# Attention stage: the preparing chain one chunk sooner, and each chunk's maxima products ahead of its attention products

## The diff under test

`LAG` is the number of chunks by which TensorE's maxima products trail its attention products. It goes from 1 to 0, and in every chunk the maxima products are now issued ahead of the attention products. The wait for the moved maxima rows stays directly ahead of the attention products. On all engines the steps of the preparing chain move one chunk sooner: the transposition of z and its reading, the two splittings by ScalarE, the square and the logarithm, and on VectorE `scale_heads`, `rotate`, `head_totals`, `centre` and `variance`. The other parts (`negated1`, `negated2`, `divide`, `attended`, `add_output`, the projection, `scale`) keep their chunks. No instruction is added or removed.

```diff
--- before.py
+++ after.py
@@ -555,7 +555,7 @@
     CH = 2
     NC = H * BT // CH
     RING = 8
-    LAG = 1
+    LAG = 0
     QUAD = 4
     VC = 32
     QKR = 2 * D + 1
@@ -911,14 +911,14 @@
 
             def step(i, u, attend, finish, maxima_, prepare, project_, scale_):
                 for c in range(NC + 2):
+                    if maxima_ and 0 <= c - LAG < NC:
+                        if (c - LAG) % (NC // 2) == 0:
+                            wait(pe, stacked[1 - u][(c - LAG) * 2 // NC], of_parity(i + 1, 1 - u, STACK_DMAS))
+                        maxima_chunk(i, 1 - u, c - LAG)
                     if attend and c % (NC // 2) == 0 and c < NC:
                         wait(pe, max_moved[u][c * 2 // NC], of_parity(i, u, PARTS))
                     if attend and c < NC:
                         attend_chunk(i, u, c)
-                    if maxima_ and 0 <= c - LAG < NC:
-                        if (c - LAG) % (NC // 2) == 0:
-                            wait(pe, stacked[1 - u][(c - LAG) * 2 // NC], of_parity(i + 1, 1 - u, STACK_DMAS))
-                        maxima_chunk(i, 1 - u, c - LAG)
                     if attend and c == 2:
                         wait(pe, v_ready, i + 1)
                     if attend and c >= 3 and c % 2 and c // 2 - 1 < NC // 2:
@@ -927,7 +927,7 @@
                         x_to_T(i + 3)
                     if attend and c == 2:
                         maxima_to_T(i, 1)
-                    if prepare and c == 3:
+                    if prepare and c == 2:
                         z_to_T(i + 2)
                     if project_ and c in (4, 6):
                         project(i + 3, c // 2 - 2)
@@ -996,13 +996,13 @@
                         negated2(i, 1)
                     if project_ and c in (4, 6):
                         projected(i + 3, 1 - u, c // 2 - 2)
-                    if prepare and c == 4:
+                    if prepare and c == 3:
                         b = i + 2
                         wait(act, zT_ready, b + 1)
                         wait(act, parts_stored[1 - u], of_parity(b - 1, 1 - u, 2))
                         act.activation(zpart[:, :, 0, :], zT[:, :].rearrange("p (s t) -> p s t", s=2), ACT.Copy
                                        ).then_inc(part1_ready, 1)
-                    if prepare and c == 6:
+                    if prepare and c == 5:
                         wait(act, rest_ready, i + 3)
                         act.activation(zpart[:, :, 1, :], zrest[:, :].rearrange("p (s t) -> p s t", s=2), ACT.Copy
                                        ).then_inc(part2_ready, 1)
@@ -1015,11 +1015,11 @@
                     if finish and c == 11:
                         wait(act, attT_psum, i)
                         act.activation(attT[:, :], bank[B_X][:, 0:BT * P], ACT.Copy).then_inc(attT_ready, 1)
-                    if project_ and c == 13:
+                    if project_ and c == 12:
                         wait(act, centred_ready, i + 4)
                         wait(act, rope_ready, i + 4)
                         act.activation(square[:, :, :], centred[:, :, :], ACT.Square).then_inc(square_ready, 1)
-                    if project_ and c == 15:
+                    if project_ and c == 14:
                         wait(act, spread_ready, i + 4)
                         act.activation(newton[:, :, :], spread[:, :, :], ACT.Ln).then_inc(ln_done, 1)
                         wait(act, ln_done, i + 4)
@@ -1176,7 +1176,7 @@
                 for c in range(NC):
                     if maxima_:
                         maxima_chunk(i, c)
-                    if prepare and c == 1:
+                    if prepare and c == 0:
                         scale_heads(i + 2)
                     if attend and c == 2:
                         negated1(i, 1)
@@ -1184,15 +1184,15 @@
                         scale(i + 4)
                     if finish and c in (6, 9):
                         divide(i - 1, c // 3 - 2)
-                    if project_ and c == 8:
+                    if project_ and c == 7:
                         rotate(i + 3, 1 - u)
                     if maxima_ and c == 9:
                         negated1(i + 1, 0)
+                    if project_ and c == 10:
+                        head_totals(i + 3)
                     if project_ and c == 11:
-                        head_totals(i + 3)
-                    if project_ and c == 12:
                         centre(i + 3)
-                    if project_ and c == 14:
+                    if project_ and c == 13:
                         variance(i + 3)
                     if finish and c == 15:
                         add_output(i - 1)
```

## The program it belongs to

```python
    b, c, dims = x.shape
    kv = _ln(x, kvn_w, kvn_b) @ kv_w + kv_b
    kv = kv.reshape(b, c, 2, HEAD, HD).transpose(2, 0, 3, 1, 4)
    k, v = (kv[0], kv[1])
    q = (_ln(x, qn_w, qn_b) @ q_w + q_b).reshape(b, c, HEAD, HD).transpose(0, 2, 1, 3)
    q = _rotary(q, x, rh_w, rh_b)
    k = _rotary(k, x, rh_w, rh_b)
    qn = _ln(q, ln_w, ln_b)
    kn = _ln(k, ln_w, ln_b)
    scores = jnp.einsum('bhqd,bhkd->bhqk', qn, kn) / np.sqrt(HD).astype(np.float32)
    attn = jax.nn.softmax(scores, axis=-1)
    a = jnp.einsum('bhqk,bhkd->bhqd', attn, v)
    a = a.transpose(0, 2, 1, 3).reshape(b, c, dims)
    return a @ out_w + out_b
```

## Where the time went without the edit

| what | value |
|---|---|
| median of 3 runs | 3,154.28 us (3,153.39 to 3,155.84) |
| profiled execution: its own time | 3,153.83 us |
| profiled execution: span of the trace | 3,152.0 us |
| PE (TensorE) busy, share of the span | 2,160.3 us, 69% |
| DVE (VectorE) busy | 1,970.0 us, 63% |
| ACT (ScalarE) busy | 1,112.5 us, 35% |
| POOL (GpSimd) busy | 1,522.7 us, 48% |
| first and last maxima reduction of the attention stage | 344.8 us, 1,058.3 us |
| maxima reductions (16 in each of 32 steps) | 512 of 686 ns |

### Its profile

How to read it: one execution, slowest core, us unless ns; L and a number is a source line. 1 busy time by engine, 2 the same in 40 slices (tenths; PEclk the granted TensorE clock), 3 DMA queues, 4 the chain that set the end, 5 groups by cost and what they waited for, 6 DMA issues and landing times. The chain is left out here.

```text
span 3152.0 us, 55215 instructions
## 1 busy us (share of the span) xinstructions
PE 2160.3 (69%) x14052; PEld 1479.2 (47%) x14053; DVE 1970.0 (63%) x5649; ACT 1112.5 (35%) x2153; POOL 1522.7 (48%) x1687
## 2 busy tenths in 40 slices
PE   3184588888888637744999992058885379999900
PEld 1173244444444315543888882023333358888700
DVE  7764588888888486586232654368888933336632
ACT  3121366666666432221444441011111134444400
POOL 0010333333333100137777777746662677777674
PEclk9597699999999868955999996579997589999955
DMA  2900232232323100022565652100002145656523
GB/s 66 320 0 4 62 76 70 72 72 70 75 67 78 33 1 1 1 106 82 165 171 165 170 164 78 50 4 0 0 0 84 41 130 166 170 158 171 148 53 85
DMA packets 336803, 269.88 MB, mean 86 GB/s; under 512 B 42380, under 2 KB 310354, under 8 KB 336210
## 3 DMA queue, kind: packets, MB, share of 16 engines
q1 hardware_dynamic: 202578, 151.46, 17.1%
q0 software_dynamic: 32768, 67.17, 7.1%
q10 hardware_dynamic: 101376, 50.34, 6.6%
HBM read 141.22 MB, written 125.83 MB: 85 GB/s over the span
## 5 line engine op out<-in xcount | busy, mean ns | idle before, releaser
L1164 DVE TENSOR_REDUCE att_maxima<-all_psum 128x2 f32<-128x512 f32 x512 | 345.6, 686 | 134.9 <-PE all_psum L828 120.4
L1344 POOL DMA_INDIRECT slots_x<-moe_b_x_scaled,moe_b_pos x256 | 255.2, 997 | 139.4 <-issue 77.7
L1344 POOL DMA_INDIRECT slots_x<-moe_a_x_scaled,moe_a_pos x256 | 255.3, 997 | 127.2 <-issue 77.8
L957 ACT ACTIVATE att_exps<-all_psum 128x512 f32<-128x512 f32 x512 | 288.5, 584 | 42.2 <-PE all_psum L817 41.4
L1355 POOL DMA_INDIRECT moe_b_gathered<-slots_y,moe_b_pos x256 | 247.4, 966 | 86.8 <-issue 78.9
L1355 POOL DMA_INDIRECT moe_a_gathered<-slots_y,moe_a_pos x256 | 247.9, 969 | 83.9 <-issue 80.6
L817 PE MATMUL all_psum<-att_q_stack,att_k_stack 128*128 128x256 bf16 x1024 | 194.6, 278 | 69.9 <-ACT att_exps L957 36.6
L828 PE MATMUL all_psum<-att_k_stack,att_q_stack 128*128 128x256 bf16 x1024 | 200.7, 279 | 31.0 <-DMA att_q_stack<-zeros 10.7
L1681 DVE TENSOR_SCALAR moe_a_lin<-all_psum 128x512 f32<-128x512 f32 x96 | 66.4, 691 | 248.1 <-ACT moe_a_act_glu L1519 247.7
L1681 DVE TENSOR_SCALAR moe_b_lin<-all_psum 128x512 f32<-128x512 f32 x96 | 66.4, 691 | 247.0 <-ACT moe_b_act_glu L1519 246.6
L1429 PE MATMUL all_psum<-moe_a_w,moe_a_slot_x_T 128*128 x768 | 185.2, 385 | 0.0
(11 more groups left out here) (498 smaller groups left out, 5303.3 us busy)
## 6 DMA issues: line engine op xcount, KB each, us to landing
slots_x<-zeros SPq DMA_DIRECT2D x48, 512.0 KB, 6.9
moe_a_slot_x<-slots_x SPq DMA_DIRECT2D x96, 256.0 KB
slots_y<-moe_a_slot_y ACTq DMA_DIRECT2D x96, 256.0 KB
moe_b_slot_x<-slots_x SPq DMA_DIRECT2D x96, 256.0 KB
slots_y<-moe_b_slot_y ACTq DMA_DIRECT2D x96, 256.0 KB
att_k_stack<-att_parts SPq DMA_DIRECT2D x192, 96.0 KB
att_parts<-att_qk_parts SPq DMA_DIRECT2D x64, 192.0 KB, 2.2
att_q_stack<-att_parts SPq DMA_DIRECT2D x128, 64.0 KB
```

The costliest lines, as they stand in the source:

```text
L957: act.activation(probs[:, c % RING, :], bank[B_ATT[c % 2]], ACT.Exp, scale=float(1.0 / np.sqrt(DH))).then_inc(exp_ready, 1)
L1164: dve.tensor_reduce(maxima[:, qt, CH * pair:CH * (pair + 1)], bank[B_MAX[c % 2]].rearrange("p (h k) -> p h k", h=CH), AXX, ALU.max).then_i ...
L1344: pool.indirect_dma_start(out=slots_x, out_offset=bass.IndirectOffsetOnAxis(ap=pos[:, t, k:k + 1], axis=0), in_=xs_all[:, t, :], in_offset ...
```

## Measured

Run time went down by 1.8%.

| | before | after |
|---|---|---|
| time, median of 4 runs | 3,154.94 us (3,153.39 to 3,155.84) | 3,096.16 us (3,095.84 to 3,097.83) |
| ratio after / before | | 0.9816, 95% interval 0.98 to 0.9831 |
| span of the profiled execution | 3,152.0 us | 3,094.5 us |
| first and last maxima reduction of the attention stage | 344.8, 1,058.3 us | 341.3, 998.7 us |

The kernel is 58.8 us faster, 1.8%. Two executions, one of the kernel before (4,736.78 us) and one with LAG and order alone (4,364.63 us), took over a third longer than every other of their kernel; without them no median here would fall by more than 1.1 us.

A forecast was written before the change was run, and what follows sets the result against it. The prediction took the steady attention step to be held by a ring through SyncE's queue, no engine being full. A net 1.1 us over about 30 steps gave 3154 - 33 = 3121 us, range 3097 to 3160 us.

The forecast's parts named there:

- the ring: Steady attention step, 22.34 us: store, stack loads, maxima rows in SyncE's queue, then TensorE's next first attention product; could shorten 1.40 us.
- The store comes forward by one chunk, 1.40 us.: SyncE's queue: store of the parts, and with it stack loads and maxima rows, move forward by 22.34 / 16 = 1.40 us.
- a bank to reduce: TensorE's order: maxima products ahead of the rows' wait give VectorE work while rows land; it idled 89.1 us in 600 us.
- negated remainders: VectorE's two negated maxima remainders come sooner after the transposition they read and will wait for ScalarE, about 0.8 us each.
- 1.1 us a step: Steady attention stage: net gain of a step, 21.2 us for the new one; about 30 full steps give 33 us.
- No engine is full: Steady attention step of 22.34 us: VectorE busy 18.30 us, TensorE 18.82 us; VectorE keeps 2.9 us idle in the new step.
- the 33.0 us: TensorE's waits for the exponentials in 600 us, cited beside 21.9 us for the maxima rows.

The follow-up runs named there:

- the late logarithm: Kernel before with the preparing chain one chunk sooner, but ScalarE's logarithm and second exponential still after chunk 15's exponentials, LAG 1, attention products first: 3,206.49 us.

## Afterwards

### Why the time fell by more than forecast, and why the ring was the wrong cause

The main cause of the measured gain of 58.8 us is that ScalarE no longer waits in front of its logarithm for VectorE's head variance. Before the change this wait was 1.78 us at the end of every step (43.1 us in 24 steps), the next exponentials stood behind it, and TensorE stood behind those. It is absent from the changed kernel. Two pairs of kernels show what it is worth with `LAG` 0. Putting back VectorE's variance alone by one chunk, in the changed kernel, brings a wait of 1.52 us a step at the logarithm and 42.9 us of time (3,139.05 us against 3,096.16 us). And two kernels that differ only in the group of the variance (rotation to logarithm) took 3,141.83 us with it in its old place and a wait of 1.04 us, and 3,098.17 us with it one chunk sooner and no wait. Of the ten kernels timed, the three with at most 0.32 us of this wait took 3,096 to 3,098 us, and the seven others, the kernel before among them, with 1.04 to 1.93 us, took 3,139 us or more.

It takes both halves of the change. LAG 0 with the new order on TensorE alone gave 11.3 us (3,141.83 against 3,153.09 us). The preparing chain a chunk sooner alone cost 24.5 us (3,177.63 us), and its part that leads to the variance, alone and with the logarithm left in its place, cost 25.8 us (3,177.10 against 3,151.29 us). With LAG 1, VectorE gets the maxima products of a chunk only while TensorE is at the next chunk, so that "after the maxima of chunk 13" comes late against ScalarE's chunk 14; the wait was 1.93 us with the whole chain sooner, and 1.35 us with the variance group sooner and the logarithm left in its place. That this offset is the reason is read from the programs; what the runs show is that with the variance group moved the wait stays at LAG 1 and goes at LAG 0.

Point by point:

- **"The step is held by a ring: TensorE's first attention product waits for the maxima rows, behind stack loads, behind the store." Wrong, and the step that failed.** The wait was in the rows (21.9 us in 600 us), but it ran beside a longer one. With the rows issued ahead of the last stack loads, in the kernel before, TensorE's waits for them fell from 36.8 to 5.5 us (400 to 950 us, weight loads included) and the time stayed (3,154.46 against 3,153.09 us, ratio 0.9991 to 1.0011). The maxima products now waited 0.54 us for the last load, but the first attention products started 0.72 us sooner against the logarithm, and the exponentials and the third chunk still started behind the logarithm as before. With the path to the store put back in the changed kernel the time rose by 2.0 us only, which is less than the kernel before differed between sets of runs (3,151.29 to 3,154.94 us).
- **"The store comes forward by one chunk, 1.40 us." About right, but not the cause.** Measured from VectorE's residual add it came forward by 11.49 - 9.68 = 1.81 us, and the rows by as much. With the path to the store put back the store was issued 11.9 to 12.3 us behind the residual add (four steps from 591 to 667 us), and the time was 3,098.17 us.
- **"The maxima products ahead of the wait for the rows give VectorE a bank to reduce." Not a cause.** With the attention products put first again the time was 3,096.90 us. What is left of TensorE's part is LAG 0.
- **"VectorE's negated remainders will now wait for ScalarE, which costs part of it." Wrong.** All 53 of them between 400 and 950 us show no idle time of VectorE in front of them, as the 49 of the kernel before do.
- **"1.1 us a step over about 30 full steps, 33 us." Too small.** A middle step fell from 22.69 to 21.06 us, by 1.63 us. Of that 22.51 - 21.06 = 1.45 us show in steps at the full clock, and 0.18 us is that 4 of 24 steps had a stretch at the lower clock before and none has after. Over the 26 steps of the steady loop that is 42.5 us. The forecast counted the filling and draining of the pipeline as a few more steps of 1.1 us each; they gave 11.6 - 1.6 + 4.3 = 14.3 us.
- **"No engine is full; VectorE keeps idle time." Right.** VectorE's busy share of a step rose from 82% (18.30 of 22.30 us) to 88% (18.38 of 20.87 us), and TensorE now waits for VectorE's maxima (46.6 us in 550 us, with more on its weight loads).

That the direction came out right was in part luck: the wait that mattered went because the preparing chain contains the variance, and the forecast moved that chain only for the sake of the store. A sign of the right wait stood in the profile before. The wait of ScalarE for the variance was in the same list of waits, with more than twice the time of the one for the rows ahead of a product (48.6 us against 21.9 us, from 400 to 1,000 us; waiter, what released it, total us, times, longest us):

```profile
ACT att_newton L1024 <- DVE att_head_variance L1148: 48.6, 27, 1.9
```

The size of a wait alone does not tell what it holds up, but the exponentials for which TensorE waited 33.0 us came right behind this one in ScalarE's order. The forecast took the 33.0 us as one more sign of the ring instead of asking what the exponentials had waited for.

Three things stay open. LAG 0 alone leaves 1.04 us of the wait, and no run separates its own gain at the full clock (0.94 us a step) from that of the shorter wait. In that kernel the forecast's ring is not idle either: in 12 of 24 steps ScalarE, behind its logarithm, stood some 0.26 us more for the first attention product, which had waited for the rows, and no run takes the rows alone away there. And the steps of the kernel before are alike, yet only 4 of 24 ran into the lower clock; what picks them was not tried.

### What to carry to other kernels

When several engines run fixed programs side by side, look for waits that stand ahead of work which another engine needs, and follow an engine's wait back by one more step: who was the releaser itself waiting for? Move a producer sooner only together with what feeds it: the same move was worth 24.5 us of loss with the maxima one chunk behind, and a gain of 45.7 us (3,141.83 to 3,096.16 us) with them in the same chunk. A wait that a transfer ends can be real and cost nothing; take it away alone before building on it, and look again once another wait is gone.

### What the runs showed of the hardware

A short pause of TensorE was followed by a lower clock in many steps. With the variance put back, TensorE was idle from 647 to 648 us and nearly idle to 648.9 us; its granted clock was 0.76 in the next window and 0.50 in the one after, and the 256-column products, 273 ns at the median, were recorded at up to 421 ns in the kernel before. Steps with such a stretch took 0.7 us more than the others in that kernel (22.80 against 22.08 us), and 1.8 us more with LAG and order alone (23.40 against 21.57 us), though the shape of the steps differs too. The variants with the chain sooner, LAG alone, the variance put back, the late logarithm or the variance group alone had it in 12 to 24 of 24 steps, the kernel before in 4, the changed one in none; this is a part of what a small wait cost. With the variance put back a mean step took 1.47 us more than in the changed kernel (22.53 against 21.06 us), and 1.02 us of that show in steps at the full clock. The Trainium skill, "TensorE: Matmul & The Clock Gate", Part 1, says that the array's clock is gated by how busy TensorE has lately been, and its table of this gate has two states, 1.2 and 2.4 GHz; the 0.50 and 1.00 of these windows agree with it.

ScalarE's logarithm waited 1.78 us, and the reading of the attended values behind it in ScalarE's program began at 908.15 us, although the value product that it reads had ended at 906.62 us (905.98 + 0.64 in the timeline): a wait held up the work behind it that was ready. The Trainium skill, "Perfetto Trace Analysis", section "The 4-stage abstract model", puts the wait for semaphores ahead of an instruction's execution, and these rows agree with it.
